# Softmax, transposes and first hop of a graph layer by row tile, in a four-layer GNN kernel

### What is the reference?

```python
for L in (L0, L1, L2, L3):
    h = maximum(layernorm(x), 0);  x = x + L(h, adj)

# L0: hypergraph conv, H = (adj != 0): two convs  Dn * H (Be * H^T (h @ W^T)) + b, ReLU and LayerNorm between
# L1: graph attention with K = 3 hops
Xw = X @ Wv + bv
sj = Xw @ aw[:d, 0];  si = Xw @ aw[d:, 0]
e = leaky_relu(sj[:, None, :] + si[:, :, None] + ab[0], negative_slope=0.2)
alpha = A * exp(e)
transition = alpha / (sum(alpha, axis=-1, keepdims=True) + 1e-12)
H = 0;  Xk = X
for k in range(3):
    H = H + Xk @ Wk[k] + bk[k]
    Xk = transition @ Xk
out = relu(H)
# L2: 8 heads of 32: tanh(A * (Xc Xp^T)) @ Xp, ReLU
# L3: relu((A @ x) @ kernel) * mask
```

### What does the change do?

VectorE adds the 1e-12, takes the reciprocal and scales for each row tile by itself, so the chain c_rs becomes four, and f_sums goes. The transposes of f_tt go by row tile i (one PSUM bank holds the four column blocks of a row tile), and the copies write a column stripe of all four blocks of tr_h and tr_l. The first hop is added by halves of its rows (q) over all j, its own term (f_r1) is split in two as well, and the order of banks and the lists of steps of all engines are new. In TensorE's list, f_tt 0 and the last f_q now stand before L3's k_out, and f_y 1 after k_outT 1. The lists of ScalarE, GpSimd and SyncE, and those of the first and last turns, are changed to match; they are left out here.

```diff
@@ -176,8 +176,8 @@
         pv_acc = ctx.enter_context(nc.psum_tensor("pv_acc", [P, N], F32))
 
 
-        TILES = ("m m u u c c c c z z z z w w v n n y y h h s q q q q t t t t r r x x").split()
-        BANKS = (0, 2, 1, 0, 2, 1, 0, 2, 1, 0, 2, 1, 0, 2, 1, 1, 0, 2, 1, 0, 2, 1, 0, 2, 0, 2, 2, 1, 0, 2, 1, 0, 2, 1)
+        TILES = ("m m u u c c c c z z z z w w v n n y y h h s q q q q t t r t t r x x").split()
+        BANKS = (0, 2, 1, 0, 2, 1, 0, 2, 1, 0, 2, 1, 0, 2, 1, 1, 0, 2, 1, 0, 1, 2, 1, 0, 1, 0, 1, 0, 1, 0, 2, 0, 2, 1)
         M, U, CV, ZT, XW, ST, M2, Y, HT, SJ, Q, TT, R, X2 = "m u c z w v n y h s q t r x".split()
 
...
         c_dn = Chain(sem("c_dn"), 3)
-        c_rs = Chain(sem("c_rs"), 3)
+        c_rs = [Chain(sem(f"c_rs{i}"), 2) for i in range(NT)]
+        masked = Signal(sem("masked"), NT)
         c_stat = Chain(sem("c_stat"), 2)
 
...
@@ -663,12 +664,12 @@
                 act.activation(exp_s(i), bank_of(SJ, 0)[:], ACT.Exp, bias=si[:, i, 1:2],
                                scale=SLOPE).then_inc(exp_made.sem, 1)
 
-            def f_tt(g, j):
-                if j == 0:
+            def f_tt(g, i):
+                if i == 0:
                     if seen(g, 1):
                         act.wait_ge(x2_full.sem, x2_full.after(g, 2, ago=1))
-                act.wait_ge(tt_full.sem, tt_full.after(g, j + 1))
-                copy(tr_h[:, j], bank_of(TT, j)[:], tt_hi)
+                act.wait_ge(tt_full.sem, tt_full.after(g, i + 1))
+                copy(tr_h[:, :, i * P:(i + 1) * P], bank_of(TT, i)[:].rearrange("p (j n) -> p j n", j=NT), tt_hi)
 
...
@@ -1118,31 +1119,30 @@
 
             def f_mask(g, i):
                 dve.wait_ge(max_made.sem, max_made.after(g, i + 1))
-                ins = dve.scalar_tensor_tensor(rows[:, i], adj_n[:, i], 1.0, rows[:, i], ALU.mult, ALU.mult,
-                                               accum_out=rs[:, i:i + 1])
-                if i == NT - 1:
-                    c_rs.begin()
-                    c_rs.link(ins)
-
-            def f_sums(g):
-                here(c_rs, g)
-                c_rs.link(dve.tensor_scalar(rs[:], rs[:], 1e-12, None, ALU.add))
-                here(c_rs, g)
-                c_rs.link(dve.reciprocal(rs[:], rs[:]))
-                c_rs.end()
+                dve.scalar_tensor_tensor(rows[:, i], adj_n[:, i], 1.0, rows[:, i], ALU.mult, ALU.mult,
+                                         accum_out=rs[:, i:i + 1]).then_inc(masked.sem, 1)
 
             def f_trans(g, i):
-                dve.wait_ge(c_rs.sem, c_rs.after(g, c_rs.per))
-                dve.tensor_scalar(rows[:, i], rows[:, i], rs[:, i:i + 1], None, ALU.mult).then_inc(trans_made.sem, 1)
-
-            def f_tt(g, j):
-                if j == 0:
+                c = c_rs[i]
+                one = rs[:, i:i + 1]
+                dve.wait_ge(masked.sem, masked.after(g, i + 1))
+                c.begin()
+                c.link(dve.tensor_scalar(one, one, 1e-12, None, ALU.add))
+                here(c, g)
+                c.link(dve.reciprocal(one, one))
+                here(c, g)
+                dve.tensor_scalar(rows[:, i], rows[:, i], one, None, ALU.mult).then_inc(trans_made.sem, 1)
+                c.end()
+
+            def f_tt(g, i):
+                if i == 0:
                     if seen(g, 1):
                         dve.wait_ge(xp_full.sem, xp_full.after(g, 2, ago=1))
                     if seen(g, 2):
                         dve.wait_ge(o_full.sem, o_full.after(g, 2, ago=2))
-                dve.wait_ge(tt_hi.sem, tt_hi.after(g, j + 1))
-                low(tr_l[:, j], bank_of(TT, j)[:], tr_h[:, j], tt_lo)
+                dve.wait_ge(tt_hi.sem, tt_hi.after(g, i + 1))
+                v = slice(i * P, (i + 1) * P)
+                low(tr_l[:, :, v], bank_of(TT, i)[:].rearrange("p (j n) -> p j n", j=NT), tr_h[:, :, v], tt_lo)
 
             def f_r(g, k):
                 v = slice(k * 2 * D, (k + 1) * 2 * D)
@@ -1213,145 +1213,144 @@
 
             def turn(b):
                 run_turn(b, G, (
-                    (0, bn, 0, 0), (1, offset, 2), (3, bn, 4, 3), (3, variance, 4), (3, offset, 4), (1, f_hT, 0),
-                    (1, f_hT, 1), (2, k_xc), (2, k_split, 0), (1, f_q, 0), (1, f_q, 1), (2, k_split, 1),
-                    (0, bn, 0, 1), (1, f_max, 0), (1, f_mask, 0), (1, f_q, 2), (1, f_max, 1), (1, f_q, 3),
-                    (1, f_mask, 1), (1, f_max, 2), (3, k_ax, 0), (1, f_max, 3), (1, f_mask, 2), (0, bn, 0, 2),
-                    (3, k_ax, 1), (3, k_mask), (1, f_mask, 3), (1, f_sums), (0, bn, 0, 3), (1, f_trans, 0),
-                    (1, f_trans, 1), (1, f_trans, 2), (1, f_trans, 3), (1, f_tt, 0), (1, f_tt, 1), (1, f_tt, 2),
-                    (1, f_tt, 3), (0, variance, 0), (2, k_unit, 0, 0), (0, offset, 0), (0, f_H), (2, k_unit, 0, 1),
-                    (2, k_unit, 1, 0), (1, f_r, 0), (0, f_HT, 0), (0, f_HT, 1), (2, k_unit, 1, 1), (0, f_h0),
-                    (0, f_dn, 0), (2, k_unit, 2, 0), (0, f_HT, 2), (1, f_r, 1), (2, k_unit, 2, 1), (0, f_dn, 1),
-                    (0, f_HT, 3), (2, k_unit, 3, 0), (0, f_be), (0, f_dn, 2), (1, f_x2, 0), (2, k_unit, 3, 1),
-                    (1, f_x2, 1), (1, bn, 3, 0), (0, f_m, 0), (0, f_dn, 3), (1, bn, 3, 1), (0, f_m, 1),
-                    (2, k_unit, 4, 0), (0, f_dn2), (2, k_unit, 4, 1), (1, bn, 3, 2), (1, bn, 3, 3), (0, f_u, 0),
-                    (1, variance, 3), (0, f_u, 1), (2, k_unit, 5, 0), (0, f_conv1, 0), (0, f_conv1, 1),
-                    (2, k_unit, 5, 1), (0, f_conv1, 2), (0, bn, 1, 0), (0, f_conv1, 3), (1, offset, 3),
-                    (0, bn, 1, 1), (0, bn, 1, 2), (0, bn, 1, 3), (0, f_zT, 0), (0, f_zT, 1), (0, variance, 1),
-                    (0, f_zT, 2), (0, f_zT, 3), (0, f_stat), (2, k_unit, 6, 0), (2, k_unit, 6, 1),
-                    (2, k_unit, 7, 0), (0, f_xw, 0), (0, f_xw, 1), (2, k_unit, 7, 1), (0, f_m2, 0), (2, k_outT, 0),
-                    (0, f_m2, 1), (1, k_hT), (0, f_y, 0), (0, f_y, 1), (2, k_outT, 1), (0, bn, 2, 0),
-                    (0, bn, 2, 1), (0, bn, 2, 2), (0, bn, 2, 3), (2, bn, 4, 0), (0, variance, 2), (2, bn, 4, 1),
-                    (2, bn, 4, 2),
+                    (0, bn, 0, 0), (3, k_outT, 0), (0, bn, 0, 1), (3, k_outT, 1), (1, f_y, 0), (1, f_y, 1),
+                    (1, bn, 2, 0), (1, bn, 2, 1), (1, bn, 2, 2), (1, bn, 2, 3), (1, variance, 2), (3, bn, 4, 0),
+                    (1, offset, 2), (3, bn, 4, 1), (0, bn, 0, 2), (0, bn, 0, 3), (3, bn, 4, 2), (3, bn, 4, 3),
+                    (3, variance, 4), (2, k_split, 0), (1, f_hT, 0), (1, f_hT, 1), (3, offset, 4), (2, k_xc),
+                    (1, f_q, 0), (2, k_split, 1), (1, f_max, 0), (1, f_q, 1), (1, f_mask, 0), (1, f_q, 2),
+                    (1, f_trans, 0), (3, k_ax, 0), (1, f_max, 1), (3, k_mask), (0, variance, 0), (1, f_mask, 1),
+                    (3, k_ax, 1), (1, f_max, 2), (1, f_trans, 1), (1, f_q, 3), (1, f_mask, 2), (1, f_tt, 0),
+                    (0, offset, 0), (1, f_trans, 2), (1, f_tt, 1), (1, f_max, 3), (1, f_mask, 3), (1, f_tt, 2),
+                    (1, f_trans, 3), (2, k_unit, 0, 0), (2, k_unit, 0, 1), (1, f_tt, 3), (2, k_unit, 1, 0),
+                    (1, f_r, 0), (2, k_unit, 1, 1), (0, f_H), (2, k_unit, 2, 0), (0, f_HT, 0), (0, f_HT, 1),
+                    (2, k_unit, 2, 1), (1, f_r, 1), (0, f_h0), (0, f_HT, 2), (0, f_HT, 3), (0, f_be),
+                    (2, k_unit, 3, 0), (0, f_dn, 0), (2, k_unit, 3, 1), (1, f_x2, 0), (0, f_dn, 1), (1, f_x2, 1),
+                    (1, bn, 3, 0), (0, f_dn, 2), (1, bn, 3, 1), (1, bn, 3, 2), (0, f_m, 0), (0, f_m, 1),
+                    (2, k_unit, 4, 0), (2, k_unit, 4, 1), (0, f_dn, 3), (1, bn, 3, 3), (0, f_u, 0), (0, f_dn2),
+                    (0, f_u, 1), (1, variance, 3), (2, k_unit, 5, 0), (2, k_unit, 5, 1), (0, f_conv1, 0),
+                    (0, f_conv1, 1), (0, f_conv1, 2), (0, f_conv1, 3), (0, bn, 1, 0), (0, bn, 1, 1),
+                    (1, offset, 3), (0, bn, 1, 2), (0, f_zT, 0), (0, f_zT, 1), (0, bn, 1, 3), (0, f_zT, 2),
+                    (0, variance, 1), (2, k_unit, 6, 0), (0, f_zT, 3), (0, f_stat), (2, k_unit, 6, 1),
+                    (2, k_unit, 7, 0), (0, f_xw, 0), (0, f_xw, 1), (2, k_unit, 7, 1), (1, k_hT), (0, f_m2, 0),
+                    (0, f_m2, 1),
                 ))
 
...
@@ -1532,24 +1531,25 @@
                     pairs += three(hh, hl, wq[:, 0, c], wq[:, 1, c])
                 products(ps[:, 0:D + 2], pairs).then_inc(q_full.sem, 1)
 
-            def f_tt(g, j):
-                pe.wait_ge(trans_made.sem, trans_made.after(g, NT))
-                ps = bank(g, TT, j)
-                for i in range(NT):
-                    ins = pe.transpose(ps[:, i * P:(i + 1) * P], rows[:, i, j * P:(j + 1) * P], ident[:])
+            def f_tt(g, i):
+                pe.wait_ge(trans_made.sem, trans_made.after(g, i + 1))
+                ps = bank(g, TT, i)
+                for j in range(NT):
```

(81 more changed lines are left out.)

524 lines of the change are left out of this document (245 added, 279 removed).

### Where does the old version spend its time?

One profiled execution on the slowest core, in us unless ns is written; L12 is line 12 of the kernel. 1 busy time (PEld: TensorE's weight loads), 2 busy tenths in 40 slices (PEclk: granted clock), 3 DMA queues, 4 the chain that ended last, 5 costly groups with the idle time before them and its releaser, 6 DMA issues.

```text
span 1584.4 us, 28215 instructions
## 1 busy us (share of the span) xinstructions
PE 1458.1 (92%) x10426; PEld 1111.6 (70%) x10426; DVE 1192.4 (75%) x2669; ACT 884.6 (56%) x1501; POOL 285.6 (18%) x348
## 2 busy tenths in 40 slices
PE   5778799999999999999999999999999999999985
PEld 4677677777777677777767777776777777687733
DVE  6465777978778787787878778787877878787673
ACT  3334556565565656556565655656565565656564
POOL 3211021213012030211203021120301113130001
PEclk9789899999999999999999999999999999999998
DMA  7010112002210302121030212102121211121020
GB/s 231 1 54 14 61 48 80 28 28 71 70 61 14 109 30 68 60 79 60 13 99 28 78 60 79 60 13 85 41 79 60 79 60 53 39 74 41 14 77 31
DMA packets 58553, 92.21 MB, mean 58 GB/s; under 512 B 4288, under 2 KB 23296, under 8 KB 58496
## 3 DMA queue, kind: packets, MB, share of 16 engines
q1 hardware_dynamic: 58496, 91.44, 17.5%
HBM read 83.04 MB, written 8.39 MB: 58 GB/s over the span
## 4 chain that ended last, share of the span: by engine, by line
PE 65%; issue 16%; DVE 11%; ACT 6%; POOL 2%; DMA 1%; ACTq 0%; POOLq 0%; SPq 0%; DVEq 0%
PE ring_f L1362 40%; PE ring_b L1362 8%; PE ring_b L1645 6%; PE pv_acc L1661 6%; PE ring_f L1539 2%; POOL rstd L501 2%; ACT hf L580 2%; DVE att L1193 1%; ACT uz L570 1%; DVE m L994 1%; DVE bns L953 1%; DVE uz L994 1%; DVE tr_l L994 1%; PE ring_f L1439 1%; DVE rows L1121 1%
## 5 line engine op out<-in xcount | busy, mean ns | idle before, releaser
L1193 DVE TENSOR_TENSOR att<-ring_b,at 128x1024 f32<-128x1024 f32 x256 | 308.1, 1219 | 93.9 <-PE ring_b L1645 89.4
L728 ACT ACTIVATE att<-att 128x1024 f32<-128x1024 f32 x256 | 268.2, 1055 | 164.1 <-DVE att L1193 162.8
L501 POOL TENSOR_TENSOR rstd<-var,mhalf 128x4 f32<-128x4 f32 x80 | 81.7, 1022 | 713.9 <-DVE var L968 713.8
L1362 PE MATMUL ring_f<-w,uz 128*128 128x256 f32 (+1 forms) x896 | 191.0, 335 | 2.4 <-DVE uz L994 1.8
L1362 PE MATMUL ring_f<-m,tr_h 128*128 128x256 f32 x1024 | 190.8, 287 | 0.0
L1362 PEld LDWEIGHTS ring_f<-m,tr_h 128*128 128x128 f32 x1024 | 158.6, 191 | 22.8 <-issue 22.0
L1362 PEld LDWEIGHTS ring_f<-w,uz 128*128 128x128 f32 x896 | 152.1, 192 | 26.2 <-DVE uz L994 7.5
L1362 PEld LDWEIGHTS ring_f<-m,inc_n 128*128 128x128 f32 x1024 | 128.2, 195 | 39.5 <-issue 26.6
L1362 PE MATMUL ring_f<-m,inc_n 128*128 128x256 f32 x1024 | 135.4, 289 | 18.4 <-POOL m L505 16.2
L1362 PE MATMUL ring_f<-m,tr_l 128*128 128x256 f32 x512 | 144.5, 282 | 0.0
L1661 PE MATMUL pv_acc<-att,xp_n 128*32 128x512 f32 x1024 | 134.9, 604 | 4.5 <-ACT att L728 3.5
(11 more groups left out here) (180 smaller groups left out, 2781.9 us busy)
## 6 DMA issues: line engine op xcount, KB each, us to landing
at<-in_adjT SPq DMA_DIRECT2D x32, 1024.0 KB, 6.8
rows<-in_adjT SPq DMA_DIRECT2D x16, 1024.0 KB, 6.2
adj_n<-in_adj SPq DMA_DIRECT2D x16, 1024.0 KB, 5.4
x_in<-in_x SPq DMA_DIRECT2D x16, 512.0 KB, 3.9
out_x<-h SPq DMA_DIRECT2D x16, 512.0 KB, 6.9
wrow<-in_adj SPq DMA_DIRECT2D x16, 256.0 KB, 5.6
att<-in_Wk SPq DMA_DIRECT2D x3, 256.0 KB, 4.2
att<-in_W1T SPq DMA_DIRECT2D x1, 512.0 KB, 9.4
```

The source lines that it names most:

```text
L501: pool.tensor_tensor(rstd[k][:], var[k][:], mhalf[:], ALU.pow).then_inc(rstd_made[k].sem, 1)
L728: act.activation(v, v, ACT.Tanh).then_inc(tanh_made.sem, 1)
L1193: dve.tensor_tensor(att[:, u % 2, 2 * half:2 * half + 2], ring_b[half][:], at[:, u % NT].unsqueeze(1).broadcast_to([P, 2, N]), ALU.mult).t ...
L1362: ins = pe.matmul(dst, lhsT, rhs, start=(first and n == 0), stop=(last and n == len(pairs) - 1), skip_group_check=True)
```

### What were the times without the change?

| what | value |
|---|---|
| time, median of 3 | 1583.87 us |
| profiled execution: time, span | 1586.44 us, 1584.4 us |
| PE (TensorE) busy | 1458.1 us, 92% |
| PEld (weight load) busy | 1111.6 us, 70% |
| DVE (VectorE) busy | 1192.4 us, 75% |
| ACT (ScalarE) busy | 884.6 us, 56% |
| POOL (GpSimd) busy | 285.6 us, 18% |
| 300 to 860 us: PE, DVE busy of 560.00 us | 538.68 us, 439.83 us |
| last transposes of f_tt of two successive graphs begin at | 736.11 and 829.00 us |
| mean granted clock, share of full | 0.983 |

### Faster or slower?

New time over old: 0.9856, so faster.

The changed kernel takes 1561.13 us (median of 4 runs, 1559.49 to 1562.61) against 1583.61 us before: a ratio of 0.9856, 95% interval 0.9842 to 0.9871, so 22.5 us less. The profiled execution took 1560.9 us, its span is 1558.9 us, at a mean granted clock of 0.984 (0.983 before).

What follows compares the result with a forecast made beforehand. The prediction took TensorE to bound the kernel, so that only its waits could give time back. Its terms, -5 -15 -9 +4, summed to -25 us, so 1559 us, with 1540 to 1580 us in 8 of 10 cases.

Steps and rivals of the forecast that it cites:

- TensorE is the bound, and only its waits can give time back: Whole kernel: TensorE is busy 1458.1 of 1584.4 us, no matmul is removed, only waits can shrink, about 3.5 us a graph.
- The softmax is off the path in the loop and gives 5 us at the start: L1's scalings don't delay the loop's transposes; in the first graph, transposes start up to three tiles earlier, 5 us off.
- The gap in front of the L3 product is filled: 15 us off: Tile 0's transposes and the last q fill the L3 product's wait for a@x's low part, 21.0 us in 15 places.
- The wait for xb is filled with a half of the convolution: 9 us off: Before the L2 projection, 16 convolution matmuls, about 2 us, fill the 12.0 us wait for xb; 9 us off.
- the first gap: The L3 product's wait for the low part of a@x, 21.0 us in 15 places, to be filled for 15 us off.
- the 4 us given back: From transposes to low parts: the chain is tighter per tile and a tile can wait on VectorE, 4 us added.
- The danger named: VectorE comes late for tiles 2 and 3, TensorE waits 2.5 us more in 15 graphs: 1592 us; slower given 0.11.

### Why was the prediction right, and which of its terms were not?

**The main cause of the outcome.** The kernel is 22.5 us faster (1583.61 to 1561.13 us) because TensorE waits less while VectorE makes the attention rows of L1. With division, transposes and hop by row tile, TensorE transposes tiles 0 to 2 and adds half of the hop before VectorE has scaled tile 3: in one turn the transposes of tile 0 begin at 615.97 us and that half at 624.45 us, and tile 3 is scaled at 626.35 us. In the two profiled executions TensorE idles 26.7 us less, 15.2 us of it ahead of the loop and 11.5 us in the loop. That the kernel needs these parts is shown by taking them away: with division and scaling for all four tiles at once (and the few steps moved that this forces, the filler in front of the L3 product among them) it took 1634.65 us, 73.5 us more, and with only the first half of the hop put behind the last tile's transposes 1608.51 us, 47.4 us more. Both are slower than the kernel before, whose list was made for its own order. So those figures are what the parts are worth inside the new list, and not shares of the 22.5 us. The transposes and the hop by tile inside the old order of steps were not tried.

**TensorE is the bound, and only its waits can give time back.** Right in the main: it is busy 1458.1 us before and 1459.3 us after, and the idle time of the profiled span fell from 126.3 to 99.6 us. The equal sums hide two things: at full clock a turn of the loop has 0.4 us less busy time (89.5 to 89.1 us), and a lower clock in every second turn puts that back and more.

**The softmax is off the path in the loop and gives 5 us at the start.** The first half was right for the old order, the size at the start was too small. In graph 0 the stretch from the transposes of h1 (the input of L1) to the second hop's own term fell from 32.5 to 28.7 us (69.63 to 102.16 us before, 66.91 to 95.62 us after), and it is 32.0 us again with the division for all tiles at once. Graph 1 gains more, which the prediction passed over: the same stretch fell from 35.5 to 27.2 us (153.67 to 189.19 us before, 146.03 to 173.20 us after), and it is 34.3 us with the division for all tiles at once (149.91 to 184.17 us). Within it the scores of L2 for the graph ahead waited 5.6 us for the copy of L2's projected rows (xp_n), which ScalarE made behind all exponentials, and wait 1.2 us now that the copy stands between them; that copy stays where the change put it in the run with the division at once, and its wait is 1.3 us there, so most of graph 1's 8.3 us hangs on the work by tile. All in all the stretch ahead of the loop fell by 18.8 us in the two traces, 15 us by the means over traces with the same code there. It is the largest gain, and was forecast as the smallest. Part of it is clock: over the first 93 us TensorE's granted clock reads 0.84 before and 0.89 after, over the next 87 us 0.93 and 0.98, and in the whole stretch TensorE is busy 3.5 us less. How much the division by tile would bring there in the old lists was not measured.

**The gap in front of the L3 product is filled: 15 us off.** As a wait, right: the wait for the low part of a@x fell from 21.0 to 5.5 us. But 9.2 us of new wait appeared right behind, where the hop's own term needs a PSUM bank that VectorE has not yet emptied. In the loop that is 1.41 us down to 0.27 and 0.49 us new, so 0.65 us a turn, where the sum has 1.0 us less the 0.4 us given back for such waits.

**The wait for xb is filled with a half of the convolution: 9 us off.** The projection of L2 waited for xb, the sum to which VectorE adds L2's output. The wait went, 12.0 us to nothing, but little of the time: this step had the path wrong. The convolution feeds LayerNorm, and through it the transposes of h1 and all of L1. In the loop before, the matmuls on h1 start 4.74 us behind L2's product with ct, in the changed loop 5.75 us: 1.0 of the 1.2 us come back there, most of it as waits, 0.3 us for h1 from ScalarE (hf) and 0.4 us more for its low part (uz). Some is kept by the new order around it: from the start of the convolution's second half to the matmuls on h1 a turn takes 11.45 us before and 10.55 us in the changed kernel, of which 0.35 us is an output transpose that only moved ahead. So the step is worth between 0.2 and 0.6 us a turn, an estimate from these rows, where the sum has 0.9. In the kernel before, this filler with the attention product taken earlier removed the wait for xb and moved h1 from 4.74 to 5.94 us; with a wait of 1.72 us of the attention product itself, the kernel took 1597.10 us, 13.4 us more than before.

**What the prediction left out: the clock.** Every term was worked out at one rate of TensorE. Five of the ten loop turns of the changed kernel take 92.9 us and five 91.4 us, and the long ones hold some 4 us at a granted clock of 0.5 to 0.7 (windows from 697 to 701 us), where 0.5 is the lower of its two levels, 1.2 GHz. It falls behind a run of transposes broken by waits of 0.16, 0.16 and 1.07 us. With four transposes of L2 put back into that last wait, in the loop alone, the clock stayed at 1.00, all turns took 91.4 us, and the kernel took 1554.81 us, 6.3 us less. So the loop's gain is 1.5 us a turn at full clock (92.87 to 91.40 us), of which half is lost to the clock. Ten turns fell from 928.7 to 921.6 us, 7.1 us; with the clock kept up they took 913.9 us, 14.8 us less. The terms of the sum have 15 us for them (10 of the 15 places of the first gap, 10 us, all of xb's 9 us, less the 4 us given back). The loop was over-sized by what the clock took; at full clock its sum was met, though partly by time that no term had. The Trainium skill, "TensorE: Matmul & The Clock Gate", section "A second HAM failure mode: psum-queue depth-cycling", describes a kernel whose clock goes back and forth because TensorE is idle for moments between groups of matmuls. By that, the trace here agrees in kind, with 1.07 us as the longest of the waits in a long turn. Such moments alone don't explain it: the turns of the kernel before have waits of 1.41 and 1.20 us, and their clock reads 1.00.

**Why the total came out all the same.** By place the forecast has 8 us ahead of the loop (5 us and 3 of the 15 places of the first gap), 15 us in the loop and 2 us behind it. Measured: 15 us ahead of it by the means, 7 us in it, and 0.5 us lost behind it. The start was under-sized by about as much as the loop was over-sized, so that 1559 us came close to 1561.13 us is in good part luck.

**The danger named was near the right one.** It was that VectorE comes late for the later tiles. That is what a small move brings about: with the first half of the hop put behind the last transposes, the transposes of tile 3 wait 2.19 us for VectorE in a turn. A neighbour of it was not named, that the small operations hold up other work: with the sums by tile put into the kernel before, right behind each mask, and all else left as it was, the time rose to 1640.68 us: they held up the low part of a@x, TensorE waited 3.64 us a turn instead of 1.41, and the L3 product behind took up to 5.49 us instead of 3.06 at the low clock. The change has another list for VectorE, where only one scaling (705.72 us) stands ahead of the two low parts of a@x (706.29 and 709.73 us), and the next (711.31 us) behind them.

### What carries over to other kernels?

Before a wait is counted as gained because filler goes into it, follow the filler's own consumers: the half convolution here hides a wait of 1.2 us, but it feeds the chain to h1, which came 1.0 us later for it. Break a reduction into tiles only together with the steps that use the tiles, and place each small piece in the slower engine's queue behind what the bounding engine waits for; here the pieces alone, in the old order, cost 57 us. Compare the turns of a loop with each other and lay the granted clock beside them; two lengths of turn with the same work are the sign of a clock that falls now and then.

### What did the runs show of the hardware that was not expected?

Some waits of 1 to 4 us on TensorE cost more than themselves, and the length of the wait does not tell which. Behind a wait of 1.07 us, 6 matmuls of 512 columns took 2.57 us in every second turn and 1.63 us in the others, though the wait was the same in both. With the sums by tile in the kernel before, 24 matmuls behind waits of 3.64 us took 4.38 to 5.49 us instead of 3.06, but 3.07 us behind the 3.24 us wait just ahead of the loop. Behind a wait of 1.41 us in every turn of the kernel before, the same 24 took 3.06 or 3.07 us, and the clock read 1.00. What the difference is was not found.

The two slowest kernels, 1634.65 and 1640.68 us, are those with the lowest mean clock, 0.967 and 0.968. With the two levels of 1.2 and 2.4 GHz, 0.968 over 1636.6 us is 105 us at the low level, against 54 us in the kernel before. If TensorE had worked all through those extra 51 us, about 25 of the 57 us would be the clock's; that is an upper estimate. TensorE's busy time rose by 18.7 us, from 1458.1 to 1476.8 us for the same 10426 matmuls, so some 19 of the 57 us are slower matmuls and the rest are waits.
